# A metaformer layer on one core: the projection of a slot put ahead of V on TensorE

**Trace summary.** The page is one execution under the profiler, slowest core; times in us unless marked ns, Lnnn a source line. Parts: engine busy times, 40 slices in busy tenths (PEclk is TensorE's granted clock), DMA queues, the critical chain, the costliest instruction groups (busy, mean ns, idle before and its releaser), DMA issues. The chain is left out here.

```text
span 3812.2 us, 153909 instructions
## 1 busy us (share of the span) xinstructions
PE 3651.2 (96%) x52814; PEld 2810.3 (74%) x52814; DVE 3370.2 (88%) x11799; ACT 3382.3 (89%) x7056; POOL 3058.3 (80%) x3753
## 2 busy tenths in 40 slices
PE   8999999999999999999999999999999999999671
PEld 5777777777777777777777777777777777777441
DVE  7888889988999889998899889998999988998771
ACT  7999999999999999999999999999999999999420
POOL 6888888888898888888888888888888888888516
PEclk9999999999999999999999999999999999999785
DMA  4555555555555555555555555555555555556561
GB/s 133 154 154 149 153 153 155 152 152 153 154 154 152 153 152 157 154 151 152 155 152 154 154 153 154 150 155 154 152 152 156 153 151 152 156 154 181 165 236 45
DMA packets 371966, 583.79 MB, mean 153 GB/s; under 512 B 89052, under 2 KB 90652, under 8 KB 371740
## 3 DMA queue, kind: packets, MB, share of 16 engines
q1 hardware_dynamic: 365648, 571.84, 52.8%
q0 software_dynamic: 4096, 8.32, 0.8%
q10 hardware_dynamic: 1996, 1.52, 0.1%
HBM read 173.05 MB, written 139.33 MB: 82 GB/s over the span
## 5 line engine op out<-in xcount | busy, mean ns | idle before, releaser
L567 POOL TENSOR_SCALAR tn<-arena_a,rstd,nmr 128x128 f32<-128x128 f32 x2048 | 890.9, 448 | 349.7 <-DVE nmr L885 342.1
L755 ACT ACTIVATE arena_b<-arena_d,nmr,rstd 128x128 f32<-128x128 f32 x2048 | 846.2, 491 | 78.3 <-DVE nmr L885 70.2
L591 POOL TENSOR_TENSOR rstd<-vareps,minus_half 128x8 f32<-128x8 f32 (+1 forms) x521 | 848.5, 1629 | 13.0 <-DVE vareps L916 13.0
L579 POOL TENSOR_TENSOR arena_a<-arena_d,bp_sb 128x512 f32<-128x512 f32 x512 | 654.0, 1277 | 66.3 <-POOL tn L567 6.5
L598 POOL TENSOR_TENSOR arena_c<-arena_c,rc 128x512 f32<-128x512 f32 x512 | 536.9, 1049 | 168.7 <-DVE rc L970 168.7
L862 DVE TENSOR_TENSOR arena_a<-bank,arena_a 128x512 f32<-128x512 f32 x512 | 350.0, 684 | 280.6 <-PE bank L703 278.9
L669 PE MATMUL bank<-arena_b,w_sb 128*128 128x512 f32 x1024 | 578.2, 647 | 1.1 <-ACT arena_b L774 1.1
L662 PE MATMUL bank<-arena_b,arena_c 128*32 128x128 f32 x16384 | 543.5, 273 | 9.4 <-DMA arena_b<-arena_c 9.2
L703 PE MATMUL bank<-wp_sb,oT 128*128 128x128 f32 x4096 | 542.3, 276 | 1.9 <-ACT oT L764 1.6
L648 PE MATMUL bank<-arena_a,arena_b 128*32 128x128 f32 x16384 | 541.8, 273 | 2.2 <-ACT bank L778 2.2
L696 PE MATMUL bank<-w_sb,arena_b 128*128 128x128 f32 x4096 | 541.3, 275 | 0.0
(11 more groups left out here) (138 smaller groups left out, 6765.8 us busy)
## 6 DMA issues: line engine op xcount, KB each, us to landing
arena_d<-in_x SPq DMA_DIRECT2D x512, 256.0 KB, 3.0
arena_a<-arena_b SPq DMA_DIRECT2D x2048, 64.0 KB
arena_b<-arena_c SPq DMA_DIRECT2D x2048, 64.0 KB, 2.0
out<-arena_a SPq DMA_DIRECT2D x512, 256.0 KB, 3.1
arena_a<-in_L_ffn_weight SPq DMA_DIRECT2D x40, 256.0 KB, 7.0
arena_b<-in_L_ffn_weight SPq DMA_DIRECT2D x40, 256.0 KB, 6.5
w1h<-in_L_ffn_weight SPq DMA_DIRECT2D x24, 256.0 KB, 4.6
w2h<-in_L_ffn_weight SPq DMA_DIRECT2D x24, 256.0 KB, 4.3
```

Of the source, the lines that this page charges most:

```text
L567: ins = pool.tensor_scalar(tn[k][:, C * j:C * j + C], t[:, C * j:C * j + C], rstd[i][:, 4 + j:5 + j], nmr[i][:, 4 + j:5 + j], ALU.mult, AL ...
L579: pool.tensor_tensor(b, xin[(u - XT) % 4].rearrange("p (j c) -> p j c", j=J), bp_sb[:, :].unsqueeze(1).to_broadcast([P, J, C]), ALU.add)\
L591: pool.tensor_tensor(rstd[i][:, lo:hi], vareps[i][:, lo:hi], minus_half[:, lo:hi], ALU.pow)\
L755: ins = nc.scalar.activation(xn[i][:, C * j:C * j + C], xin[(u - XN) % 4][:, C * j:C * j + C], ACT.Identity, bias=nmr[i][:, j:j + 1], scal ...
```

**Timings so far.**

| | before |
|---|---|
| median of 3 runs | 3814.16 us (3813.52 to 3815.18) |
| the profiled execution's own time | 3814.09 us |
| its span | 3812.2 us |
| TensorE matmul busy (PE) | 3651.2 us, 96% |
| TensorE weight loads busy (PEld) | 2810.3 us, 74% |
| VectorE busy (DVE) | 3370.2 us, 88% |
| ScalarE busy (ACT) | 3382.3 us, 89% |
| GpSimd busy (POOL) | 3058.3 us, 80% |
| mean granted TensorE clock | 0.979 of full speed |

**Computes.**

```python
x = x + conv(_ln_c(x))                       # window attention
t = x.reshape(16, 128*128, 128)
t = t + ffn(_ln_t(t))                        # 64 experts, each takes 8 tokens of an image

def conv(x):
    qkv = xw @ w_qkv                         # xw: windows of 16 tokens x 128 channels
    q, k, v = jnp.split(qkv, 3, axis=-1)     # 4 heads of 32
    attn = softmax(einsum('nqhd,nkhd->nhqk', q, k) / sqrt(32))
    out = einsum('nhqk,nkhd->nqhd', attn, v)
    return out @ w_proj + b_proj             # the projection

def ffn(x):
    probs = softmax(einsum('bsd,ed->bse', x, gate_w) + gate_b, axis=1)
    topv, topi = top_k(probs, 8)             # for each expert, over the tokens
    ...                                      # gather, weigh, two matmuls an expert, scatter-add
```

**Modification.** The block that computes the projection (has(PV), the second one) stands ahead of V's matmuls instead of behind them. Its waits and its matmuls are the same.

```diff
                         ins.then_inc(t_turned, 1)
+                    if has(PV):
+                        pe.wait_ge(oT_ready, n - PV + 1)
+                        after(pe, t_ready, n - PV)
+                        for j in range(J):
+                            ins = pe.matmul(ps_y[:, P * j:P * j + P], oT[(u - PV) % 2][:, P * j:P * j + P],
+                                            wp_sb[:, :], start=True, stop=True)
+                        ins.then_inc(y_done, 1)
                     if has(QKV):
                         i = (u - QKV) % 2
                         after(pe, v_ready, n - QKV)
...
                         ins.then_inc(v_done, 1)
-                    if has(PV):
-                        pe.wait_ge(oT_ready, n - PV + 1)
-                        after(pe, t_ready, n - PV)
-                        for j in range(J):
-                            ins = pe.matmul(ps_y[:, P * j:P * j + P], oT[(u - PV) % 2][:, P * j:P * j + P],
-                                            wp_sb[:, :], start=True, stop=True)
-                        ins.then_inc(y_done, 1)
```

**Forecast.** The prediction took TensorE to bound the kernel, about 3528 of the 3814 us. It summed 3814 + 19 (stalls in chunks) - 5 (fewer waits for the gate's logits) = 3828 us, 8 times in 10 between 3797 and 3865.

**Outcome.** New time over old: 1.0077, so slower.

The changed kernel takes 3841.85 us (median; 3841.78 to 3846.76) against 3814.16 us: a ratio of 1.0077, 95% interval 1.0059 to 1.0095. It is slower by 28 us. The profiled execution, 3846.76 us, is the slowest of the three and lies 32.7 us above the one of before, so sums over its trace come out larger than 28 us.

What follows compares the result with a forecast made beforehand.

Steps and rivals of the forecast that it cites:

- TensorE is the limit: Where the change acts: projections 6.89 us apart, no matmul added or removed, about 3528 us of the 3814 stay.
- The copy of oT, 0.40 us late for the new place: ScalarE's copy of oT ends at 1547.85, the projection's weight loads would start at 1547.45.
- a shift of phase: Earlier projection lets VectorE's residual add, nmr and ScalarE's oT copy come earlier, absorbing most of the 0.40 us lateness.
- the 205 us: Loss if the 0.40 us lateness of oT were kept up in all 512 slots; not expected.
- A stall in each chunk: Slots with extra exponentials and copies on ScalarE: 0.3 us in each of 64 chunks, 19 us lost.
- About 5 us back from waits for the gate's logits: VectorE's earlier start takes off a few of the waits for the gate's logits, about 5 us.
- The way to the other side: Earlier residual add lets more TensorE slots run in 6.89 us, saving 0.02 a slot: 3804 us; faster by over 0.2%: 0.20.

**Why the prediction was right, and where it missed.**

**The main cause.** The loss sits in slot 7 of every chunk of eight slots, with a tail in slot 0 behind it: TensorE waits there for oT. In six chunks of eight two things meet. In slot 6 V ends 0.89 us later in the order, ScalarE stands 0.46 us at the copy of V, and behind it come the chunk's two exponentials, 1.14 us each, then xn and oT, without a gap. In slot 7 the projection wants that oT 0.89 us earlier. With the old order in slot 6 alone the kernel took 3817.13 us, with the old order in slot 7 alone 3816.36, and with the new order in slots 6 and 7 alone 3844.19, against 3814 us before and 3841.85 with the whole change. So each half is needed for nearly all of the loss, and both together give the whole of it. In the third chunk of the eight, where VectorE also does pair work (on the best tokens of the image pair before), V's late end has no part: ScalarE is late already when it comes to the copy of V, and the early place in slot 7 meets it alone. Those chunks add 4.6 of the 24.5 us that slot 7 gained in 56 chunks.

**TensorE is the limit, and the exchange costs it nothing by itself.** Right. In the chunks without pair work projections come 6.89 us apart in slots 1 to 6 in both orders, and V's and the projection's matmuls take 275 and 277 ns each on average, as they did (275 and 276).

**The copy of oT, 0.40 us late for the new place in the slot that was read, becomes a shift of phase and not a loss in every slot.** The outcome was right, in part by luck: the slot that was read was a bad sample, and in most slots there was no lateness to turn into a shift. The slot is slot 1 of a third chunk with pair work, one chunk in eight, in which VectorE runs late. In the kernel before, oT ended after the start of V's weight loads in only 65 of 448 slots, by 30.9 us in all; over all slots it ended ahead of it by 1.4 us in the median. So the 205 us were never at stake. The shift did come where oT had been late outside slot 7: in the slot that was read oT ended 0.15 us ahead of the projection's loads after the change, and the 49 such slots, late by 16.8 us before, had an excess of 3.5 us after and 6.1 before. VectorE's waits for the projection fell from 140.5 to 42.5 us in 2000 us, and outside slots 7 and 0 of a chunk TensorE's projections lost 7.5 us after and 8.2 before, over 56 chunks, against a clean pace of 6.892 us.

**A stall in each chunk, in the slots with extra work on ScalarE, as V's copy comes later and oT is wanted earlier.** Right in the mechanism for six chunks of eight, too small in the size: this is the term of the sum that missed. It was taken as 0.3 us in each of 64 chunks, 19 us, a size set below the 0.40 of the slot that was read, which is not one of those that stall. The slot that pays is the one with the least margin: before, in chunks without pair work, oT ended 1.6 us ahead of the early place in slots 1 to 3 and 6, and 0.13 us ahead in slot 7. After, the stall measured 0.49 us in such a chunk, 0.39 in slot 7 and 0.10 in slot 0 right behind it. In the third chunk with pair work slot 7 was 1.41 us over, where it had been 0.76 before; ScalarE was late there without any wait for V, which the prediction did not have. Slots 7 and 0 together gained 28.7 us over 56 chunks, 0.51 a chunk; over 64 that would be 33 us in place of 19. That is for the profiled execution, which lost 32.7 us in all; the median lost 28.

**About 5 us back from waits for the gate's logits.** Roughly right: slot 4, where TensorE had waited after ScalarE's extra copy, went from 4.3 to 0.8 us over the 56 chunks. The row that the prediction named held less, 1.4 us in 2000 us.

So 3828 us was predicted and 3841.85 measured, within the range of 3797 to 3865, the loss about twice the forecast. The way to the other side, in which the earlier residual add speeds up TensorE's slots, was there only in slot 4: in the chunks without pair work there was nothing to speed up, since before the change they lost 0.1 us in all against 6.892 us a slot.

**What stays open.** With the first exponential put ahead of V's copy, so that it filled ScalarE's wait, 16 of the 28 us came back (3825.99 us): the excess sank from 13.7 to 3.5 us in the chunks without pair work, and only from 29.4 to 22.5 in those with it. In the third of these the exponential then waits for VectorE's late index search and holds up the copy of V, and slot 7 was 1.77 us over. In the second V's end and ScalarE's own lateness mix: slot 7 was 0.38 to 0.64 us over with the whole change, and stalled 0.05 to 0.58 with slot 6 put back. No run moved VectorE's pair work, so that it makes ScalarE late there is read from the trace and not tested. The 3 us by which the kernels with slot 6 or slot 7 put back lie above before are not shown by the times: their intervals reach below 1. For slot 6 the profiled execution does have 5.8 us more excess than before, most of it in the third chunks.

**What to carry to other kernels.**

In a pipeline of slots an exchange of two blocks on the limiting engine moves two deadlines: one consumer gets its data earlier, the other later, and the moved block wants its own input earlier. Check each against the slot with the most extra work on the engines between, not against an average one, nor against the one that a stretch of the trace happens to show; here slots 1 to 6 took the change without harm. And where the trouble sits in one slot of a period, the order can differ by slot: putting back one slot of eight undid about nine tenths of the loss.

**What the runs showed that was not expected.**

VectorE's wait for the projection, by far its longest on the page before, was worth nothing. It fell by 98 us in 2000 us with the whole change, which was slower. Much of it only moved: in the same stretch VectorE now waits 55.8 us for the matmuls of the scores and 28.6 us for ScalarE's exponential of them, where the kernel before shows none and 1.5. With the change in slots 6 and 7 alone it stayed at 145.3 us, and the time was the same 28 to 30 us over.

One late instruction also spreads over more than its own slot: a stall of 0.39 us in slot 7 was followed each time by 0.10 us in slot 0, and with slot 6 or slot 7 put back both were gone in the chunks without pair work.
